# Stationary expert weights, routing in eight pieces and another end in a decoder layer

### What is the reference?

```python
logits = flat @ router_w + router_bias
top_w, top_i = top_k(softmax(logits), 2)
norm_w = top_w / (sum(top_w) + 1e-6)
routed = combine[:, 15:16] * flat
for e in range(15):
    y = silu(flat @ expert_gate_w[e]) * (flat @ expert_up_w[e]) @ expert_down_w[e]
    routed = routed + combine[:, e:e + 1] * y
gate = conv(hidden, conv_w, taps=3, causal)
shared = silu(gate) * (hidden @ shared_up_w) @ shared_down_w
x = x + shared + routed
```

### Which lines change?

Three things are changed. The expert products of gate and up use the weights as the stationary operand: VectorE and ScalarE each copy one block's weights from the address in a register into `w_gu` ahead of the products, whose output is then already transposed, and the second transposes and their copy go. Routing is cut in eight parts, four of which stand in `between`, between the two masked copies of a step. At the end the last quarter has banks of its own (4 and 5), its first product stands before the expert loop, the third quarter's down product before the last pair's, and the last rows are loaded from two queues.

```diff
-        psX, psG, psH, psY = bank[0:2], bank[2:4], bank[4:6], bank[6:8]
+        psX, psG, psY = bank[0:2], bank[2:4], bank[6:8]
+        gate_bank, up_bank = bank[0:2] * 2, bank[2:4] * 2
+        gate_bank[NCH - 1], up_bank[NCH - 1] = bank[4], bank[5]
...
 # queue of SyncE, end
-            for r in range(CHT):
+            for r in range(2):
                 load_last(sp_, r)
...
 # ScalarE
+            def hold(s):
+                e = act.value_load(tab_e[0:1, 2 * s + 1:2 * s + 2], min_val=0, max_val=NX - 1)
+                if s >= 2:
+                    act.wait_ge(gu_ps, s - 1)
+                act.activation(w_gu[:, s % 2, 1, :], w_all[:, ds(e, 1), 0:2 * KE * FI].rearrange("p a n -> p (a n)"), ACT.Copy).then_inc(up_held, 1)
             def tile_step(s):
                 if s < NPAIR:
...
                     act.activation(xT[:, s % 2, :], psX[s % 2], ACT.Copy).then_inc(xT_ready, 1)
+                    if s == 0:
+                        hold(0)
...
+                    act.activation(sgt[:, i % 2, :], psG[i % 2][:, 0:2 * P], ACT.Silu).then_inc(sgt_ready, 1)
+                if 1 <= s < NPAIR:
+                    hold(s)
...
             silu(3)
+            act.wait_ge(o_ready, 2 * CHT)
+            pairs_out(act, NCH - 1)
+            for r in range(2, CHT):
+                load_last(act, r)
             store(act, 4)
...
 # VectorE: routing
+            def between(i):
+                route(i, ((RANK_STEP, (route_hot,)), (RANK_STEP + 1, (route_shift,)), (RANK_STEP + 2, (route_weights,)), (RANK_STEP + 3, (route_shares,))))
...
                     for s in range(2):
+                        if s:
+                            between(i)
                         dve.wait_ge(scores_ps, 2 * i + s + 1)
                         dve.copy_predicated(halves(sc, s), halves(mask_sb[:, par, :], s), psB[:, 2 * s:2 * s + 2, 0:SB]).then_inc(masked, 1)
...
-                for after, parts in ((LOGIT_STEP, (route_logits, route_top, route_hot)), (RANK_STEP, (route_rank, route_place, route_rows)),
-                                     (RANK_STEP + 1, (route_state, route_weights)), (RANK_STEP + 2, (route_table,))):
+                route(i, ((LOGIT_STEP, (route_logits, route_top)), (RANK_STEP, (route_rank, route_place)),
+                          (RANK_STEP + 1, (route_rows, route_state)), (RANK_STEP + 2, (route_table,))))
...
 # VectorE: expert loop (its hold(s) copies the first block's weights, tensor_copy, signal gate_held)
                 if s < NPAIR:
+                    if s >= 1:
+                        hold(s)
                     dve.wait_ge(xT_ps, s + 1)
...
-                if 0 <= s - 2 < NPAIR:
-                    i = s - 2
-                    dve.wait_ge(hT_ps, i + 1)
-                    if i >= 2:
-                        dve.wait_ge(y_ps, i - 1)
-                    dve.tensor_copy(hT[:, i % 2, :], psH[i % 2][:, 0:2 * P]).then_inc(hT_ready, 1)
...
+                    dve.tensor_tensor(hT[:, i % 2, :], sgt[:, i % 2, :], psG[i % 2][:, 2 * P:4 * P], ALU.mult).then_inc(hT_ready, 1)
...
-            gated(3)
             dve.wait_ge(o_ready, CHT * 3)
             shared_add(2)
+            gated(3)
...
 # TensorE
             up(2)
+            pe.wait_ge(ptlo_ready, NGRP * NT)
+            gate(3, 0, 1)
...
-                    for a in range(2):
-                        last = pe.transpose(psH[i % 2][:, a * P:(a + 1) * P], ht[:, i % 2, a, :], ident[:, :])
-                    last.then_inc(hT_ps, 1)
...
+                    pe.wait_ge(gate_held, i + 1)
+                    pe.wait_ge(up_held, i + 1)
                     for a in range(2):
-                        e = held[i][a]
-                        for k in range(KE):
-                            cols = slice((k * 2 + a) * P, (k * 2 + a + 1) * P)
-                            wcols = slice(k * 2 * FI, (k + 1) * 2 * FI)
-                            last = pe.matmul(psG[i % 2][:, a * 2 * FI:(a + 1) * 2 * FI], xT[:, i % 2, cols],
-                                             w_all[:, ds(e, 1), wcols].rearrange("p a n -> p (a n)"), start=(k == 0), stop=(k == KE - 1))
+                        for o in range(2):
+                            for k in range(KE):
+                                cols = slice((k * 2 + a) * P, (k * 2 + a + 1) * P)
+                                wcols = slice((2 * k + o) * FI, (2 * k + o + 1) * FI)
+                                last = pe.matmul(psG[i % 2][:, (2 * o + a) * P:(2 * o + a + 1) * P],
+                                                 w_gu[:, i % 2, a, wcols], xT[:, i % 2, cols],
+                                                 start=(k == 0), stop=(k == KE - 1))
...
+                if s == NPAIR + 1:
+                    pe.wait_ge(xT_ready, NPAIR)
+                    down(2)
...
-            gate(3)
+            gate(3, 1)
+            pe.wait_ge(rank_read, NCH)
             up(3)
-            pe.wait_ge(yt_ready, NPAIR)
-            down(2)
             down(3)
```

More of the change, by code:

```diff
@@ L91 @@
 NPAIR = NTILE // 2
-XT, YT = 4, 3
+XT, YT, YB = 4, 3, 2 * CHT
 LAST_PAIR = [min((2 * (c + 1) * BANK + NX * (P - 1)) // P, NTILE) // 2 for c in range(NCH)]
@@ L98 @@
 MASK_GAP = 718
-W_GAP = 6376
+W_GAP = 4840
 LATE_EXPERTS = 3
@@ L922, in attend_and_route @@
             xT = sb("xT", [P, 2, KE * 2 * P], F32, second)
-            hT = sb("hT", [P, 2, 2 * P], F32, second)
-            sgt, ht, yt = sb("sgt", [P, 2, 2, FI], F32, second), sb("ht", [P, 2, 2, FI], F32, second), sb("yt", [P, YT, 2, DM], F32, second)
+            sgt, hT, yt = sb("sgt", [P, 2, 2 * P], F32, second), sb("hT", [P, 2, 2 * P], F32, second), sb("yt", [P, YT, 2, DM], F32, second)
             xt = sb("xt", [P, XT, 2, ROW], F32, second)
+            w_gu = sb("w_gu", [P, 2, 2, 2 * KE * FI], F32, second)
             with ExitStack() as end:
-                yb = sb("yb", [P, NT - CHT, 2 * DM], F32, end)
+                yb = sb("yb", [P, YB, 2 * DM], F32, end)
             sb("gap2", [P, W_GAP], F32, second)
@@ L958, in attend_and_route @@
         xT_ps, xT_ready = sem("xT_ps"), sem("xT_ready")
-        gu_ps, sgt_ready, ht_ready = sem("gu_ps"), sem("sgt_ready"), sem("ht_ready")
-        hT_ps, hT_ready = sem("hT_ps"), sem("hT_ready")
+        gate_held, up_held = sem("first_weights_held"), sem("second_weights_held")
+        gu_ps, sgt_ready, hT_ready = sem("gu_ps"), sem("sgt_ready"), sem("hT_ready")
         y_ps, yt_ready, yrow_ready = sem("y_ps"), sem("yt_ready"), sem("yrow_ready")
@@ L964, in attend_and_route @@
         o_ready, stored = sem("o_ready"), sem("stored")
+        gate_bank, up_bank = bank[0:2] * 2, bank[2:4] * 2
+        gate_bank[NCH - 1], up_bank[NCH - 1] = bank[4], bank[5]
         def down_bank(c, r):
-            return bank[4 + r] if c == NCH - 2 else bank[6 + r]
+            return bank[(6, 6, 0, 2)[c] + r]
         cv_src = [bank[k][:, 0:KS * P].rearrange("p (t n) -> p t n", t=KS) for k in range(KE)]
@@ L986, in load_y @@
             for t in range(CHT * c, CHT * (c + 1), 2):
-                eng.dma_start(yb[:, t:t + 2, :], yv[:, t:t + 2, :]).then_inc(yb_in[c], 16)
+                eng.dma_start(yb[:, t % YB:t % YB + 2, :], yv[:, t:t + 2, :]).then_inc(yb_in[c], 16)
         def load_last(eng, r):
             t = CHT * (NCH - 1) + r
-            eng.dma_start(yb[:, r, :], yv[:, t, :]).then_inc(xt_in[r], 16)
+            eng.dma_start(yb[:, t % YB, :], yv[:, t, :]).then_inc(xt_in[r], 16)
         def wait_y(eng, t):
@@ L1226, in silu @@
                     act.wait_ge(t1_ready, c - 1)
-                act.activation(sg[:, c % 2, :], bank[c % 2], ACT.Silu).then_inc(sg_ready, 1)
+                act.activation(sg[:, c % 2, :], gate_bank[c], ACT.Silu).then_inc(sg_ready, 1)
             act.wait_ge(pv_ps, NT)
@@ L1245, in tile_step @@
                     if i >= 2:
-                        act.wait_ge(ht_ready, i - 1)
-                    act.activation(sgt[:, i % 2, :, :], psG[i % 2].rearrange("p (a n) -> p a n", a=2)[:, :, 0:FI], ACT.Silu).then_inc(sgt_ready, 1)
+                        act.wait_ge(hT_ready, i - 1)
+                    act.activation(sgt[:, i % 2, :], psG[i % 2][:, 0:2 * P], ACT.Silu).then_inc(sgt_ready, 1)
+                if 1 <= s < NPAIR:
+                    hold(s)
                 if 0 <= s - 2 < NPAIR:
@@ L1255, in tile_step @@
                     act.activation(yt[:, i % YT, :, :], psY[i % 2].rearrange("p (a n) -> p a n", a=2), ACT.Copy).then_inc(yt_ready, 1)
+            act.wait_ge(tab_ready, 1)
+            act.wait_ge(w_exp_in, 16 * 3 * NX)
             for s in range(NPAIR + 2):
@@ L1309, in route_weights @@
             def route_weights(c):
-                tiles = slice(CHT * c, CHT * (c + 1))
                 dve.wait_ge(ex_out, c + 1)
@@ L1316, in route_weights, with route_shares @@
                 link(dve.reciprocal(den[:, :], den[:, :]))
+            def route_shares(c):
+                tiles = slice(CHT * c, CHT * (c + 1))
                 dve.tensor_tensor(pp[:, 0, tiles], rp[:, :], den[:, :], ALU.mult)
```

(52 more changed lines are left out.)

### What does the profiler show before the change?

One profiled execution on the slowest core, in us unless ns is written; L12 is line 12 of the kernel. 1 busy time (PEld: TensorE's weight loads), 2 busy tenths in 40 slices (PEclk: granted clock), 3 DMA queues, 4 the chain that ended last, 5 costly groups with the idle time before them and its releaser, 6 DMA issues. The chain is left out here.

```text
span 712.6 us, 10356 instructions
## 1 busy us (share of the span) xinstructions
PE 616.1 (86%) x3078; PEld 395.5 (56%) x3078; DVE 586.6 (82%) x1023; ACT 428.2 (60%) x786; POOL 479.1 (67%) x409
## 2 busy tenths in 40 slices
PE   7969859996599973578997799999999999899995
PEld 5333213341134310044545799998989985688873
DVE  6777999999999999999997877788888885445455
ACT  3687897797897888758683444454444431344430
POOL 2379989989999899999892343343465446165552
PEclk9989988999799996589999999999999999999999
DMA  7293345535155554943423756443633124445644
GB/s 173 75 215 77 69 91 119 118 82 122 33 120 118 119 119 91 246 93 78 111 93 97 225 182 196 133 162 100 210 99 122 59 90 138 125 150 166 221 140 148
DMA packets 61604, 91.33 MB, mean 128 GB/s; under 512 B 13573, under 2 KB 46536, under 8 KB 61550
## 3 DMA queue, kind: packets, MB, share of 16 engines
q1 hardware_dynamic: 52990, 76.98, 41.0%
q0 software_dynamic: 3936, 8.72, 3.3%
q10 hardware_dynamic: 4624, 4.98, 2.1%
HBM read 36.54 MB, written 22.62 MB: 83 GB/s over the span
## 5 line engine op out<-in xcount | busy, mean ns | idle before, releaser
L621 DVE TENSOR_TENSOR_SCAN h<-ps,hlast,b_in 128x512 f32<-128x512 f32 x256 | 305.7, 1260 | 7.6 <-ACT ps L512 4.1
L312 POOL TENSOR_TENSOR b_in<-rep,b_rep 128x1024 f32<-128x1024 f32 x126 | 294.2, 2360 | 10.2 <-DVE h L621 9.8
L512 ACT ACTIVATE ps<-rep,neg_a 128x512 f32<-128x512 f32 x256 | 170.9, 683 | 31.8 <-DVE h L621 31.5
L822 PE MATMUL ps<-h,pick 128*32 128x512 f32 x512 | 77.2, 685 | 25.3 <-DVE h L621 25.3
L1150 POOL DMA_INDIRECT rows_by_token<-yt,yrow x46 | 45.7, 993 | 45.4 <-ACT yt L1255 22.8
L662 PE MATMUL ps<-xnT,w_in 128*128 128x512 f32 x128 | 62.9, 641 | 9.4 <-ACT xnT L366 6.1
L1204 ACT ACTIVATE pr<-sc,nb 128x1024 f32<-128x1024 f32 (+1 forms) x32 | 30.6, 958 | 58.3 <-DVE nb L1414 58.3
L1529 PE MATMUL ps<-v_hi,p_hi 128*128 128x256 f32 x208 | 58.7, 282 | 0.0
L1529 PE MATMUL ps<-v_lo,p_hi 128*128 128x256 f32 x208 | 58.4, 281 | 0.0
L1529 PE MATMUL ps<-v_hi,p_lo 128*128 128x256 f32 x208 | 57.9, 279 | 0.0
L1128 POOL TENSOR_TENSOR attn_rstd<-attn_mv,eps 128x1 f32<-128x1 f32 x14 | 4.1, 293 | 72.7 <-DVE attn_mv L1270 72.7
(11 more groups left out here) (261 smaller groups left out, 1266.4 us busy)
## 6 DMA issues: line engine op xcount, KB each, us to landing
rep<-dt_u SPq DMA_DIRECT2D x248, 128.0 KB, 2.4
mask_sb<-in_mask_BxSxS_ik_dram SPq DMA_DIRECT2D x16, 800.5 KB, 4.5
xt<-rows_by_block SPq DMA_DIRECT2D x23, 258.0 KB, 3.0
rows_by_block<-pad SPq DMA_DIRECT2D x4, 1032.0 KB, 9.0
rows_by_token<-pad ACTq DMA_DIRECT2D x4, 1024.0 KB, 6.5
yb<-rows_by_token SPq DMA_DIRECT2D x6, 512.0 KB, 4.3
w_exp<-L_ffn_expert_gate_w_dram SPq DMA_DIRECT2D x15, 128.0 KB, 4.3
w_exp<-n_L_ffn_expert_up_w_dram SPq DMA_DIRECT2D x15, 128.0 KB, 4.2
```

The lines of the kernel that those rows point to most:

```text
L312: pool.tensor_tensor(b_in[:, (t - 1) % NB:(t - 1) % NB + 2, :], u_rep[:, n % 2, j - 1:j + 1, :], b_rep[q % 2][:, g, :].unsqueeze(1).to_bro ...
L512: act.activation(psA[:, t % NDA, :], dt_rep[:, n % 2, j, :], ACT.Exp, scale=neg_a[:, k:k + 1]).then_inc(exp_ready, 1)
L621: dve.tensor_tensor_scan(h[:, QC * (s % NH) + j, :], psA[:, t % NDA, :], b_in[:, t % NB, :], hlast[:, k:k + 1], ALU.mult, ALU.add).then_in ...
L822: last = pe.matmul(psY[32 * j:32 * j + 32, :], pick[:, :], h[:, QC * (s % NH) + j, :], start=False, stop=(g == NG - 1))
```

### How long did it take before?

| what | before |
|---|---|
| median of 3 runs (lowest to highest) | 712.08 us (711.91 to 712.8) |
| the profiled execution, its own time / its span | 714.59 us / 712.6 us |
| busy: TensorE, VectorE, ScalarE, GpSimd | 616.1 / 586.6 / 428.2 / 479.1 us |
| L1408, masked copies of scores, x32: idle before them, of it waiting for TensorE | 17.5 / 15.9 us |
| L1241, copy of transposed rows to xT, 128x512, x23: mean | 594 ns |
| L1150, scatter of expert rows, x46: mean | 993 ns |
| start of the products L1733 of three late pairs | 679.68, 683.18, 686.90 us |

### What did the forecast say?

The prediction took VectorE to pace the attention, TensorE to run back to back in the expert loop, and work behind the last expert pair to bound the end: 712.1 - 6 - 3 - 2 = 701 us, range 694 to 709.

### What happened to the run time?

The kernel needs nearly the same time, 0.47% more.

The kernel became slower: 715.92 us (715.29 to 716.91) beside 712.93 us before in the same series, a ratio of 1.0047 with a 95% interval of 1.0036 to 1.0058. The span of the profiled execution grew from 712.6 to 714.9 us.

| stretch | before, us | after, us | difference, us |
|---|---|---|---|
| up to the second row maximum, not touched | 404.97 | 405.25 | +0.28 |
| attention, second to last row maximum | 167.61 | 165.85 | -1.76 |
| last row maximum to the first expert products | 42.60 | 43.04 | +0.44 |
| expert loop, first to last products | 74.65 | 78.23 | +3.58 |
| last products to the end of the span | 22.77 | 22.53 | -0.24 |

What follows compares the result with a forecast made beforehand.

Steps and rivals of the forecast that it cites:

- 6 from the attention: Attention: routing costs about 1.2 us in two steps per chunk, some 0.5 in a third; spreading it returns 6 us.
- 3 from the expert loop: Expert loop: dropped transposes and unblocked last pairs, against the cost of held weights, were counted as 3 us net.
- 2 from the end: End: one of six convolution parts (5.15 us) and the third quarter's last products leave the path, saving 2 us.
- the slack of the copy: Expert loop: ScalarE's weight copy, about 0.6 us, comes behind the Silu and must end within 1.3 us of previous products.
- The way to slower that the forecast named: Expert loop: unhidden register load ahead of ScalarE's copy, 0.45 us a pair, 10 us over 23 pairs, about 715; slower 0.10.
- two transposes fall away: Expert loop: of a pair's 3.24 us on TensorE, two transposes, about 0.22 us, disappear.
- The products, which were to cost the same: Expert loop: the products on TensorE keep their columns with the weights held.
- The late pairs: Expert loop: the last pairs, 3.6 us apart, stop waiting for the VectorE copy.
- The first pair's wait for its weights: Start of the expert loop: the first pair waits about 0.7 us because of the held weights.
- the owner of the long steps: Attention: VectorE sets the pace; steps behind ranking or with logits took 12.62 and 12.61 us, against 11.40 with only the table.
- The idle time between the two masked copies: Attention: half of the routing goes into this VectorE idle time, 15.9 us in 32 copies.
- this limit: End: the third quarter's scatter and reload follow closely behind the shortened path, so only 2 us were counted.

### Why was the prediction wrong?

The forecast was 701 us, 11 below the kernel before: 6 from the attention, 3 from the expert loop, 2 from the end. Measured were 715.92 us. The main cause is the expert loop: with the weights held, first to last products took 78.23 us instead of 74.65, because ScalarE's copy of the next weights stands behind the Silu in its program and so closes a cycle with TensorE. Putting that copy ahead of the Silu, and nothing else, brought the loop to 68.36 us and the kernel from 0.47% above to 0.94% below the time before.

**The loop, forecast 3 us shorter, measured 3.6 longer.** The step that failed was the slack of the copy. The forecast gave it 1.3 us behind the products, which is what a pair leaves beside the 1.73 us at which TensorE passes from the products to its own next work (3.24 less 0.22 less 1.73). But the Silu starts only when the products are through, 2.06 us after their start (636.43 to 638.49), which is 0.33 later. Then come Silu 0.38, address 0.26, copy 0.63 and signal 0.15 us. Together that is 1.75 us behind the 1.73, not 1.3, and a pair takes 3.48 us. TensorE by itself needs 3.09, as the run with the copy moved shows. Of the 3.6 us, 3.2 are fourteen pairs in the middle (48.68 us, 45.47 before), 0.6 the first pair; the last seven took 0.2 less. How the 3 us saved were made up the forecast did not say; the sentence before them doubted that much of the 0.22 us a pair would survive.

The way to slower that the forecast named, an address read on ScalarE that isn't hidden, is part of this cycle with 0.26 us, but only one of its terms, and no run took it away alone. It was given 0.45 us a pair over the kernel before and measured with the whole cycle 0.23 (3.48 against 3.25); a chance of one in ten was too low for it. Its total of 715 us came close to the 715.92 by luck: it counted 10 us lost in the loop and 8 saved elsewhere, where 3.6 were lost and 2.0 saved in the attention and the end.

That two transposes fall away was right, and they were worth the 0.22 us. The products, which were to cost the same, took 1.79 us instead of 1.73, so that without the cycle a pair is 0.16 us below before. The late pairs, 3.5 and 3.7 us apart before, came down to 3.48. The first pair's wait for its weights, forecast at 0.7 us, lies in the 0.44 us by which the stretch ahead of the first products grew.

The Trainium skill, page "TensorE: Matmul & The Clock Gate", section "Architectural detail: the array is 16× 32×32, not 1× 128×128", says that ScalarE's queue is strict first in, first out. The trace agrees: the copy had its buffer free when ScalarE idled 1.23 us in front of the Silu, and it did not pass it.

The same page, section "Single matmul latency", gives a single warm (full clock) bf16 matmul a fixed part of about 166 ns besides its columns. These are f32 products, but the trace has a tail of that kind: 2.04 us of a group on the chain when ScalarE waits for its end, 1.79 in the run with the copy moved, where TensorE's next work follows. No run shows what the 0.25 us between them consist of.

**The attention, forecast 6 us shorter, measured 1.8.** The step that failed is the owner of the long steps: the forecast took every one of them for VectorE's, and counted three chunks. A step's length is the distance from one row maximum to the next.

Only the ranks of the first chunk brought what was forecast: that step was VectorE's and fell from 12.64 to 11.48 us, and the one behind it from 11.92 to 11.47. A step with the logits is TensorE's: its distance stayed (12.82 before and after for the first chunk, 12.61 and 12.60 for the third), though VectorE's part was cut. In the kernel before the chain there reads

```profile
460.80 1.69 PE ps L1580 x16
462.49 4.67 PE ps L1529 x39
```

with 1.69 us of logits products in it, and after the change the same group takes the same time:

```profile
461.10 1.69 PE ps L1620 x16
462.79 4.67 PE ps L1569 x39
```

The table step of the first chunk and the logits step of the second stand one behind the other, and the chain runs through VectorE's work on the table of experts and then TensorE's logits products: 24.72 us before, 24.73 after.

The ranks of the second chunk and the step behind them were VectorE's before (12.62 and 11.93 us on the chain). After the change they took 12.08 and 12.28, with GpSimd on the chain: its fill of the scores buffer (a memset) stands behind two row scatters, and these behind a wait for the attention moments. The fill came so late that the routing piece between the two masked copies met almost no idle time. With those scatters moved ahead of that wait in the changed kernel both steps took 11.47. The idle time between the two masked copies, on which the forecast counted, was there in the kernel before:

```profile
535.52 1.08 DVE L1408 COPY_PREDICATED sc<-mask_sb,ps 128x804 f32<-128x804 int32 x1 [1.04 <-PE ps L1529]
...
547.46 1.08 DVE L1408 COPY_PREDICATED sc<-mask_sb,ps 128x804 f32<-128x804 int32 x1 [0.62 <-PE ps L1529]
```

In the changed kernel the first copy of these steps waited for the fill (0.98 and 0.97 us), and VectorE had no wait ahead of the second. The trace before gave the warning: at the second of these steps the first copy already waited 0.42 us for GpSimd. The third chunk's ranks begin at 574.75 us in the kernel before, behind the last row maximum (572.58), so they could not shorten this stretch at all.

**The end, forecast 2 us shorter, measured 0.24.** TensorE's path did shorten: from the start of the last expert pair's down products to the end of its work 11.45 us before (693.92 to 705.37) and 9.80 after (696.83 to 706.63). But the last scatters and the reload of their rows set the end. The reload was issued 10.76 us after the start of the last expert products before (689.83 to 700.59) and 10.73 after (692.37 to 703.10). Before, VectorE could take its rows without a wait by the time TensorE's products came:

```profile
700.59 1.76 SPq L991 DMA_DIRECT2D yb<-rows_by_token  x4
...
705.31 3.24 DVE L1478 SCALAR_TENSOR_TENSOR x_res<-yb,pp,x_res 128x256 f32<-128x256 f32 x8
```

Now TensorE is ready first, and VectorE waits 2.09 us for the first reloaded rows and 0.83 for the next, with two queues loading. The forecast named this limit and still counted 2 us. The end was not run alone; with the routing alone and the old end this stretch took 22.40 us, so the 0.24 us (22.77 to 22.53) are not clear of the differences between executions.

**The sum** hid these errors in one direction: each part was credited with what its old limit would release, and in each a second limit stood close by.

### What carries over to other kernels?

Before work is handed to an engine with idle time, ask where in that engine's order it goes: here a copy whose buffer was free cost 0.39 us in each pair behind an operation that waits for the bottleneck (3.48 us a pair), and nothing ahead of it (3.09). Count a hand-over between engines from the end of the whole group with its signal (2.06 us here), not from the moment at which the producer starts its own next work (1.73 to 1.79). And name the owner of each slow step from the chain of that step before crediting a cure; steps of equal length (12.62 and 12.61 us here) can belong to different engines.

### What did the runs show that was not expected?

TensorE's clock at the start of the expert loop differs between profiled executions. In the changed kernel the first products fell into a stretch with a mean granted clock of 0.58, and took 3.45 us (windows; columns: window, length, busy time and instructions of PE, PEld, DVE, ACT and POOL, granted clock, DMA share, GB/s):

```profile
611.00:614.00 3.00, 1.53 (x9) 0.84 (x8) 2.35 (x15) 1.22 (x3) 0.00 (x0) 1.00 0.90 271
614.00:617.00 3.00, 2.85 (x15) 2.88 (x16) 0.96 (x4) 1.77 (x3) 0.00 (x0) 0.58 0.56 123
```

In the changed kernel with GpSimd's two row scatters moved ahead of its wait for the attention moments, TensorE was also idle for part of the stretch ahead of and behind its first products, and stayed at full clock; those products took 2.04 us:

```profile
608.00:611.00 3.00, 1.87 (x15) 1.43 (x14) 2.67 (x15) 2.25 (x4) 0.00 (x0) 1.00 0.56 157
611.00:614.00 3.00, 1.97 (x18) 1.76 (x17) 1.42 (x5) 2.24 (x4) 0.00 (x0) 1.00 0.65 173
```

A mean of 0.58 lies near the lower of the two levels (1.2 GHz); the kernel before shows 0.54 in its stretch (614 to 617 us), after 1.13 us of work in the 3 us ahead of it. The difference is worth 1.2 to 1.5 us in the first group, as much as the whole effect of the moved scatters in the attention, and no run here tells what decides it. It bears on the small differences among the runs, not on the 9.87 us that the loop lost when ScalarE's weight copy was put ahead of the Silu: that run too had its first group slow (3.55 us).
